# Issuing the first x loads and the q, k and v weights on ScalarE's queue in a four-layer GNN kernel

## The edit

The loads of x for the first two graphs and those of Wq, Wk and Wv are taken from SyncE's list and put at the head of ScalarE's. The semaphores and the order of work on the engines stay.

```diff
@@ sync
-            def load_second():
-
-                load([(wq_s, rows(Wq)), (wk_s, rows(Wk)), (wv_s, rows(Wv))], SECOND, c["loaded_second"])
-
@@ sync, first_turns
-                load_first(); load_x(0, 0); load_x(0, 1); load_third(); load_second(); load_x(1, 1); load_x(1, 0)
+                load_first(); load_third(); load_x(1, 1); load_x(1, 0)
@@ scalar
+            def load_first_x(b):
+                act.dma_start(X0[b][:, :, :], x_rows[b],
+                              allow_slow_non_contiguous=True).then_inc(f[b]["x_loaded"], 16)
+
+            def load_second():
+
+                for dst, src in ((wq_s, Wq), (wk_s, Wk), (wv_s, Wv)):
+                    act.dma_start(dst, src.rearrange("(t p) d -> p t d", p=P),
+                                  allow_slow_non_contiguous=True).then_inc(c["loaded_second"], 16)
@@ scalar, first_turns
+                load_first_x(0); load_first_x(1); load_second()
                 matrix_hi("adjT"); x0_hi(0, 0); w0_hi(); l0_w02(0, 0); l0_w02(0, 1); x0_hi(0, 1); l0_exp(0, 0)
```

## The computation

```
def L0(x, W, a, beta, mask):            # attention on the graph
    h = x @ W; s1 = h @ a[:F]; s2 = h @ a[F:]
    e = leaky_relu(s1[:, :, None] + s2[:, None, :], 0.2) * mask
    return elu(softmax(e, 2) @ h + beta * h)
def L1(x, adj, Wq, Wk, Wv):             # masked q k product, normed rows
    q = x @ Wq.T; k = x @ Wk.T; v = x @ Wv.T
    rel = adj.T * (q @ k.T)
    return (rel / norm(rel, axis=2)) @ v
def L2(x, adj, weight, bias):           # normalised adjacency
    return (d[:, None] * adj * d[None, :]) @ (x @ weight) + bias   # d = deg ** -0.5
def L3(h, adj):                         # gated update, 3 steps
    a = concat(adj @ h, adj @ h)
    z = sigmoid(lin3(a) + lin_u3(h)); r = sigmoid(lin4(a) + lin_u3(h))
    h = (1 - z) * h + z * tanh(lin5(a) + lin_u5(r * h))
x = layernorm(x + L0(x, ...)); x = layernorm(x + L1(x, ...))
x = layernorm(x + L2(x, ...)); x = layernorm(x + L3(x, ...))
```

## Baseline

| | before |
|---|---|
| time, median of 3 runs | 1320.99 us (1319.74 to 1321.94) |
| profiled execution | 1319.56 us, span 1317.8 us |
| TensorE matmul busy | 1250.9 us, 95% |
| VectorE busy | 1026.9 us, 78% |
| ScalarE busy | 848.5 us, 64% |
| GpSimd busy | 389.7 us, 30% |
| DMA | 29.77 MB, mean 23 GB/s |
| chain that ended last | TensorE 91%, VectorE 4%, ScalarE 2%, issue 1% |

### Its profile

How to read it: one execution, slowest core, us unless ns; L and a number is a source line. 1 busy time by engine, 2 the same in 40 slices (tenths; PEclk the granted TensorE clock), 3 DMA queues, 4 the chain that set the end, 5 groups by cost and what they waited for, 6 DMA issues and landing times.

```text
span 1317.8 us, 22298 instructions
## 1 busy us (share of the span) xinstructions
PE 1250.9 (95%) x7209; PEld 1079.7 (82%) x7209; DVE 1026.9 (78%) x2406; ACT 848.5 (64%) x1692; POOL 389.7 (30%) x683
## 2 busy tenths in 40 slices
PE   4578999999999999999999999999999999999895
PEld 3467888888888888888888888888888888888674
DVE  5667877888887888878788787878887787866654
ACT  3465757667575766767676676767667676765543
POOL 1333232242324223232422323242232423222200
PEclk9879999999999999999999999999999999999998
DMA  4000000000010000001000000100000010000000
GB/s 144 17 6 27 9 9 33 17 33 16 0 40 8 32 16 32 16 0 40 8 32 16 32 16 0 45 3 32 16 32 16 0 48 0 32 16 1 33 16 17
DMA packets 27120, 29.77 MB, mean 23 GB/s; under 512 B 3281, under 2 KB 22225, under 8 KB 27089
## 3 DMA queue, kind: packets, MB, share of 16 engines
q1 hardware_dynamic: 27088, 29.37, 6.8%
HBM read 12.59 MB, written 8.39 MB: 16 GB/s over the span
## 4 chain that ended last, share of the span: by engine, by line
PE 91%; DVE 4%; ACT 2%; issue 1%; POOL 0%; DMA 0%; SPq 0%; DVEq 0%; ACTq 0%; POOLq 0%
PE aggregate L330 27%; PE front L330 26%; PE gates L330 20%; PE gates L513 7%; PE gates L520 3%; PE front L354 3%; PE aggregate L559 3%; PE aggregate L493 1%; DVE hT L1314 1%; DVE hv L1308 1%; PE front L411 1%; DMA beta_c<-in_L_gnn_beta_dram 0%; DVE keep L1301 0%; ACT hv L888 0%; DVE products L1173 0%
## 5 line engine op out<-in xcount | busy, mean ns | idle before, releaser
L330 PE MATMUL gates<-aT_hi,w_hi 128*128 128x512 f32 x384 | 153.3, 399 | 0.0
L330 PE MATMUL gates<-aT_lo,w_hi 128*128 128x512 f32 x384 | 151.7, 395 | 0.0
L330 PE MATMUL gates<-aT_hi,w_lo 128*128 128x512 f32 x384 | 151.7, 395 | 0.0
L1535 POOL TENSOR_TENSOR ln<-mv,eps 128x2 f32<-128x2 f32 x96 | 32.3, 336 | 370.0 <-DVE mv L1157 369.8
L1291 DVE SCALAR_TENSOR_TENSOR rh<-tr,hT 128x512 f32<-128x512 f32 x96 | 76.0, 816 | 51.4 <-ACT tr L874 50.1
L874 ACT ACTIVATE tr<-gates,br 128x512 f32<-128x512 f32 x96 | 65.2, 687 | 74.9 <-PE gates L330 74.6
L794 ACT ACTIVATE X<-Y,ln 128x256 f32<-128x256 f32 x128 | 69.7, 593 | 53.2 <-POOL ln L1546 53.1
L330 PE MATMUL aggregate<-adjT_hi,hN_hi 128*128 128x256 f32 x384 | 97.2, 290 | 1.0 <-issue 0.9
L1522 POOL TENSOR_TENSOR hs_lo<-X,hs_hi 128x512 fp32r<-128x512 f32 x32 | 45.7, 1428 | 167.9 <-ACT hs_hi L717 167.9
L717 ACT ACTIVATE yv_hi<-front 128x512 fp32r<-128x512 f32 x96 | 57.4, 597 | 57.5 <-PE front L330 57.0
L330 PE MATMUL aggregate<-adjT_hi,hN_lo 128*128 128x256 f32 x384 | 94.2, 282 | 0.0
(11 more groups left out here) (193 smaller groups left out, 4232.7 us busy)
## 6 DMA issues: line engine op xcount, KB each, us to landing
X<-in_x_dram SPq DMA_DIRECT2D x32, 256.0 KB, 2.7
XR<-XH SPq DMA_DIRECT2D x32, 256.0 KB, 2.4
out_dram<-YO SPq DMA_DIRECT2D x32, 256.0 KB, 2.2
tz<-in_L_gnn_w_w_dram SPq DMA_DIRECT2D x1, 512.0 KB, 6.8
tr<-in_L_gnn_w_w_dram SPq DMA_DIRECT2D x1, 512.0 KB, 7.6
rh<-in_L_gnn_w_w_dram SPq DMA_DIRECT2D x1, 512.0 KB, 8.3
hv<-in_L_gnn_W_dram SPq DMA_DIRECT2D x1, 256.0 KB, 2.8
arow<-in_L_gnn_a_dram SPq DMA_DIRECT2D x2, 128.0 KB, 3.7
```

The costliest lines, as they stand in the source:

```text
L330: mm = pe.matmul(o, l, r, start=start and j == 0, stop=stop and j == len(terms) - 1, skip_group_check=True)
```

## Expected

TensorE (95% busy) was taken to bound the kernel, so only the first 25 us could change. The sum was 1321.0 + 0.8 (delayed first group) - 0 = 1321.8 us, 8 times in 10 between 1319.4 and 1324.2.

## Timing with the edit

New time over old: 1.0041, so close to no change.

The kernel takes 1324.96 us after the change (median of 8 runs, 1323.12 to 1328.91) against 1319.58 us before (median of 8, 1318.23 to 1321.94). The ratio is 1.0041, with a 95% interval of 1.0028 to 1.0054: about 5.4 us slower, between 3.7 and 7.1 us. The profiled execution took 1325.77 us, with a span of 1324.0 us against 1317.8.

The account below looks back on a forecast made before the run.

Parts of the forecast that it names:

- What bounds the start: First 25 us: nothing runs until beta lands at 7.7 us; each microsecond that landing moves reaches the end nearly whole.
- ScalarE's issues: Start of ScalarE: five issues of about 0.5 us each, even behind the table load, done by about 4.6 us, delaying nothing.
- The earlier weights and x: Before the transposes at 24.37 us: q, k, v ten microseconds sooner give about 0; x earlier gives 0.
- The opposite view: At the start: idle DMA prevents delay, earlier weights save 1.2 us of wait twice, 1318.6 us; faster by over 0.2%: 0.08.
- The traffic beside the first group: At the start: 1.3 MB beside 0.77 MB of first loads takes 3.9 us; a fifth delays the last, 0.8 us.
- The upper end of the estimate: At the start: the worst on the slower side, the whole 3.9 us of added traffic reaching the total, 1324.9 us.
- The spare room: Up to 7.7 us: DMA 0.59 busy, its idle 41% taken as room for part of the added traffic.

## Afterwards

### Why the prediction was wrong

Main cause: the five loads put on ScalarE's queue (x of two graphs, Wq, Wk and Wv) move during the first group of loads (W0, a, adj and beta), which everything waits for, and its last load, beta, lands at 11.89 us instead of 7.71 us. These 4.2 us reach the end of the kernel: a kernel with no load moved, whose start alone was held back by 3.74 us, took 1323.99 us against 1320.16 us, 3.8 us more (2.4 to 5.7). The measured change is 5.4 us, with an interval of 3.7 to 7.1 us, where the prediction had 0.8.

**What bounds the start.** The prediction said that nothing runs until beta has landed, and that each microsecond of delay there reaches the end. That held. Between the landing and the transposes of the attention matrix lie 16.7 us in both kernels (7.71 to 24.37 us, 11.89 to 28.58 us).

**ScalarE's issues.** It said that they are done by about 4.6 us and delay nothing. They and the table load ended at 5.31 us, since the last issue took 1.17 us and not 0.5, and ScalarE then waited 7.79 us. Held.

**The earlier weights and x.** It gave them nothing, because the transposes wait for VectorE and not for the product of Wq and Wk. Held: that product no longer waits for Wv, and TensorE's idle time before the transposes only grew, from 1.20 us to 4.50 us. Wv landed 6.5 us sooner (12.8 us instead of 19.3), not ten, which changes nothing here. The opposite view, that waits on the weights would be saved and the kernel become faster, fell.

**The traffic beside the first group.** This is the step that failed. The mechanism was named, and its full price was put at 3.9 us (1.3 MB at 338 GB/s), but the sum took a fifth of it, 0.8 us, on the ground that the DMA engines were 0.59 busy. It measured 4.2 us, the whole price and a little more. That the whole price comes so near is in part luck, as the bytes behind it were others: by the landing 1.57 MB more had moved than before (2.73 against 1.16 MB), 1.30 MB of the five loads and the rest on SyncE's own queue, where loads issued behind beta moved ahead of its landing. The upper end of the estimate, 1324.9 us, equals the measured time also because the sum began at 1321.0 us, the median of three runs, and the kernel before measured 1319.58 us in eight. Parts of the change show that the delay goes with what is loaded: with x alone on ScalarE's queue (0.52 MB) beta landed 1.69 us late, with q, k and v alone (0.79 MB) 2.61 us, both 0.30 to 0.31 MB per microsecond (or 0.85 to 0.87 us for each load, as all have 256 KB). Of the 1.31 MB, 1.30 had moved by the time beta landed. With the same five loads on the same queue but begun only after the first group, beta landed at 7.21 us, so the queue as such did not hold it. SyncE's issue of beta grew from 0.47 to 1.24 us with the change, but with x alone on ScalarE's queue it took 0.47 us and beta was late all the same. With the loads ahead of beta in SyncE's queue alone it landed at 10.63 us; as it was also issued 2.56 us later there, that run does not show what the bytes alone cost, nor what two queues cost beyond one.

The spare room was misread. The 0.59 is a mean over 7.7 us that includes the time before the first packet (no DMA was busy in the first 1.5 us); between the issue of beta and its landing the kernel before had the engines 0.75 busy. The change filled what was free (199 to 288 GB/s from 2.69 us to the landing), and beta was held all the same. The Trainium skill says, in "DMA: Bandwidth & Descriptors", section "Issuing engines are not separate DMA queues", that DMAs issued by different engines run on the same 16 DMA engines and interleave, and that issuing from several saves only issue time; the trace agrees, with 1.34 MB on the one queue and 1.30 MB on the other in the same 9.2 us. The Trainium skill says on the same page, in "Queues, rings and completion order", that a load's semaphore increment lands only after every earlier write of its DMA engine, across its queues. That would fit a load of 0.5 KB that lands with 1.30 MB of the other queue done; no run here takes it apart from plain sharing.

**The clock.** The prediction left it out. In the profiled execution the first 36 matmuls of layer 1 ran at a mean granted clock of 0.82 (1.00 being 2.4 GHz) instead of 1.00 and took 8.55 us instead of 7.13, which adds 1.4 us to the late start. The 22.7 us before them were as long in both kernels and TensorE as busy (15.74 and 15.77 us), at 0.85 and 0.73. These longer matmuls are not bound to the change: the kernel with the start held back had 7.13 us there, and one with q, k and v alone on ScalarE's queue, issued only behind its copy of adj, had 8.50 us. Of the 8 runs after the change, the two with a mean clock of 0.985 and 0.986 took 1323.12 and 1323.69 us, the six with 0.977 to 0.982 between 1324.79 and 1328.91 us. The kernel before has both kinds too: of its 46 runs beside the other kernels, the 23 at 0.985 or 0.986 took 1318.49 to 1320.61 us, 1319.7 on average, 3.4 to 4.0 us less than those two. So the late start makes the loss of about 4 us, and the clock adds to it in most runs. That the later start itself brings the lower clock about was not shown.

### What to carry to other kernels

When a program starts on a group of loads, loads that move beside them can delay the last, also from another queue: here 1.31 MB cost 4.2 us of a start that nothing hides. Loads that are needed later belong behind the group, but not too late: with all five issued only after it, beta came in time, yet x came late and the kernel took 1324.70 us against 1320.61. Spare DMA share in a mean is no room unless it lies between the issue and the landing of the load that ends last. The second queue gained nothing here, as nothing on the path waited for the issues that were moved.

### What the runs showed of the hardware that was not expected

A load of 0.5 KB (4 bytes to each of 128 partitions, 467 ns to issue) took 4.5 to 9.2 us to land, by what was on its way: 4.52 us with the third group and no x behind it, 4.80 to 5.02 us with x behind it on the same queue, 9.20 us with five loads on the other queue. Its issue on SyncE grew too, to 1.24 us (1.97 us with q, k and v alone on the other queue), and the next one to 2.32 us.

A VectorE product with two inputs in SBUF took 1.4 to 1.5 us instead of 0.34 to 0.42 where it came just behind the start of GpSimd's pass over x (1.27 to 1.40 us). With q, k and v issued behind the copy of adj, ScalarE's copy of x came 0.9 us later, such a meeting followed, and the path from beta's landing to the transposes grew by 0.9 us. The Trainium skill, in "SBUF — State Buffer", section "SBUF: two separate sides", describes the port pair that VectorE and GpSimd share as an exclusive lock, which a VectorE operation with two SBUF inputs takes against a GpSimd operation that reads SBUF: the second to come is blocked until the first is done. The trace agrees: the product that began at 14.60 us beside a GpSimd pass of 14.56 to 15.83 us took 1.51 us, and ended at 16.11 us.
